# Softmax of a cross-attention: one head in four of the even PSUM banks goes to ScalarE straight from PSUM

### What does this kernel compute?

```python
def xattn(queries, keys, values, Wq, bq, Wk, bk, Wv, bv, Wo, bo):   # N=16, L=64, S=1601, H=16, D=16
    q = (queries @ Wq + bq).reshape(N, L, H, D)
    k = (keys @ Wk + bk).reshape(N, S, H, D)
    v = (values @ Wv + bv).reshape(N, S, H, D)
    sm = jnp.einsum('nlhd,nshd->nlhs', q, k) / math.sqrt(D)
    sm = jax.nn.softmax(sm, axis=1)
    attn = jnp.einsum('nlhs,nshd->nlhd', sm, v).reshape(N, L, H * D)
    return attn @ Wo + bo
...
x = x + xattn(layernorm(x), ctx, ctx, ...)
x = x + ssm(layernorm(x), ...)
x = x + experts(layernorm(x), ...)
```

### Which lines change?

In each even bank the last of the four heads, of both tiles, is left out of DVE's subtraction. ACT makes its exponential straight from PSUM with the negated maximum as the bias, one instruction of 128x64 for each tile, so four per pair. They stand between ACT's exponential of the second odd bank and its exponentials in SBUF, which now have 128x384 instead of 128x512. The count that releases the banks moves from the odd banks' exponential to the new instructions.

```diff
+        def subtracted(r):
+
+            return slice(PH * r, PH * r + PH - 1)
+
...
-                nc.scalar.activation(prob[:, pair_of(p), group_heads(r), :], bank(r), ACT.Exp).then_inc(direct_done, 1)
+                nc.scalar.activation(prob[:, pair_of(p), group_heads(r), :], bank(r), ACT.Exp)
+
+            def exponential_direct(u):
+                p, r = u // 2, 2 * (u % 2)
+                act.wait_ge(sub_ready, u + 1)
+                for e in range(2):
+                    x = PH * e + PH - 1
+                    ins = nc.scalar.activation(prob[:, 2 * p % SLOTS + e, PH * r + PH - 1, :], bank(r)[:, e, PH - 1, :], ACT.Exp,
+                                               bias=minus_max[:, u % 2, x:x + 1])
+                ins.then_inc(direct_done, 1)
 
             def exponential_rest(u):
-                rest = prob[:, pair_of(u // 2), group_heads(2 * (u % 2)), :]
-                act.wait_ge(sub_ready, u + 1)
+                rest = prob[:, pair_of(u // 2), subtracted(2 * (u % 2)), :]
                 nc.scalar.activation(rest, rest, ACT.Exp).then_inc(exp_ready, 1)
...
                 exponential_shifted(2 * i + 1)
+                exponential_direct(2 * i)
+                exponential_direct(2 * i + 1)
                 exponential_rest(2 * i)
                 exponential_rest(2 * i + 1)
...
-                nc.vector.tensor_tensor(prob[:, pair_of(p), group_heads(r), :], bank(r),
-                                        minus_max[:, u % 2, 0:2 * PH].rearrange("p (e h) -> p e h", e=2).unsqueeze(3)
-                                        .broadcast_to([P, 2, PH, L]), ALU.add).then_inc(sub_ready, 1)
+                nc.vector.tensor_tensor(prob[:, pair_of(p), subtracted(r), :], bank(r)[:, :, 0:PH - 1, :],
+                                        minus_max[:, u % 2, 0:2 * PH].rearrange("p (e h) -> p e h", e=2)[:, :, 0:PH - 1]
+                                        .unsqueeze(3).broadcast_to([P, 2, PH - 1, L]), ALU.add).then_inc(sub_ready, 1)
```

### Where does the old version spend its time?

One profiled execution on the slowest core, in us unless ns is written; L12 is line 12 of the kernel. 1 busy time (PEld: TensorE's weight loads), 2 busy tenths in 40 slices (PEclk: granted clock), 3 DMA queues, 4 the chain that ended last, 5 costly groups with the idle time before them and its releaser, 6 DMA issues. The chain is left out here.

```text
span 1501.4 us, 37283 instructions
## 1 busy us (share of the span) xinstructions
PE 1301.9 (87%) x14432; PEld 1000.5 (67%) x14432; DVE 1219.7 (81%) x1682; ACT 1026.0 (68%) x2143; POOL 1100.8 (73%) x1093
## 2 busy tenths in 40 slices
PE   6799999999999999888677777777778969999995
PEld 5788888888888888653333333333335748888884
DVE  4699999999999999967899999999997515666664
ACT  5566666666666666537899999999995215565552
POOL 2798989898989898734799999999996341444431
PEclk9999999999999999999999999999999889999998
DMA  4215131111111110039650300100000062889884
GB/s 136 53 46 142 45 92 46 46 47 45 47 46 46 46 46 9 3 55 231 92 90 3 47 2 5 45 1 1 1 1 1 16 241 95 307 305 315 305 308 139
DMA packets 106873, 133.16 MB, mean 89 GB/s; under 512 B 43274, under 2 KB 97617, under 8 KB 103256
## 3 DMA queue, kind: packets, MB, share of 16 engines
q1 hardware_dynamic: 96872, 61.61, 17.7%
q0 software_dynamic: 9840, 69.36, 13.0%
HBM read 110.47 MB, written 14.49 MB: 83 GB/s over the span
## 5 line engine op out<-in xcount | busy, mean ns | idle before, releaser
L587 POOL TENSOR_TENSOR half<-prob 128x512 f32<-128x512 f32 x208 | 265.8, 1278 | 61.9 <-ACT prob L624 56.4
L1416 DVE TENSOR_TENSOR state<-ps_u,state 128x1024 f32<-128x1024 f32 x252 | 297.3, 1219 | 7.2 <-POOL state L1279 3.2
L742 DVE TENSOR_REDUCE mx<-ps_s 128x16 fp32r<-128x1024 f32 x208 | 244.1, 1215 | 12.5 <-PE ps_s L676 12.5
L1374 PE MATMUL ps_y<-state,cz 128*32 128x256 f32 x2048 | 246.9, 383 | 1.8 <-DVE zs L1396 1.0
L619 ACT ACTIVATE prob<-ps_s 128x512 f32<-128x512 f32 x208 | 125.4, 603 | 146.5 <-PE ps_s L685 146.5
L1374 PEld LDWEIGHTS ps_y<-state,cz 128*32 128x32 f32 x2048 | 108.9, 110 | 105.8 <-issue 29.3
L1356 PE MATMUL ps_u<-x_rows,b_diag 48*128 48x256 bf16 x1024 | 79.0, 274 | 113.0 <-DVE state L1416 105.8
L1295 ACT ACTIVATE ps_a<-A,dt 128x256 f32<-128x256 f32 x378 | 160.3, 465 | 14.8 <-DVE state L1412 14.6
L592 POOL TENSOR_TENSOR quarter<-half 128x256 f32<-128x256 f32 x208 | 153.9, 740 | 16.3
L1879 POOL DMA_INDIRECT w<-in_we_dram,weight_row x54 | 51.1, 947 | 151.9 <-PE e_ps_y L1940 106.2
L1356 PEld LDWEIGHTS ps_u<-x_rows,b_diag 48*128 48x128 bf16 x1024 | 40.0, 94 | 176.4 <-DVE state L1416 157.4
(11 more groups left out here) (265 smaller groups left out, 3536.5 us busy)
## 6 DMA issues: line engine op xcount, KB each, us to landing
raw<-in_ctxT_dram SPq DMA_DIRECT2D x80, 268.0 KB, 2.8
x_rows<-ssm_x SPq DMA_DIRECT2D x96, 64.0 KB
raw<-in_ctxT_dram SPq DMA_DIRECT2D x16, 261.0 KB, 2.8
b_diag<-blank SPq DMA_DIRECT2D x2, 2048.0 KB, 9.1
slot_rows<-blank SPq DMA_DIRECT2D x1, 3483.0 KB, 17.7
xg<-slot_rows SPq DMA_DIRECT2D x27, 128.0 KB
ssm_x<-xp SPq DMA_DIRECT2D x6, 384.0 KB, 3.4
back<-y_slots SPq DMA_DIRECT2D x8, 256.0 KB, 4.5
```

The source lines that it names most:

```text
L587: pool.tensor_tensor(half[:, :, :, :], prob[:, both, heads, 0:L // 2], prob[:, both, heads, L // 2:L], ALU.add)\
L742: nc.vector.tensor_reduce(mx[:, u % 2, :], ps_s[u % 2][:, :, :].rearrange("p r (x l) -> p (r x) l", l=L), AX_X, ALU.max, negate=True).then ...
L1374: ins = nc.tensor.matmul(ps_y[g][col:col + 32, HALF * hh:HALF * (hh + 1)], m["cz"][:, quad % 2, c0:c0 + 32], state[:, g, hh, n, :], start= ...
L1416: nc.vector.tensor_tensor(h, flat(ps_u[k % 2][:, :, :]), h, ALU.add).then_inc(state_ready, 1)
```

### How long did it take before?

| | before |
|---|---|
| time, median of 3 runs | 1501.15 us (1499.22 to 1503.66) |
| the profiled execution: time, span | 1503.09 us, 1501.4 us |
| busy over the whole span: PE, DVE, ACT, POOL | 87%, 81%, 68%, 73% |
| busy from 150 to 200 us (attention) of 50 us: PE, DVE, ACT, POOL | 49.81, 46.14, 34.00, 45.76 us |
| granted TensorE clock there | 1.00 |

### What happened to the run time?

The kernel now needs 2.8% more time.

The change made the kernel slower: 1544.96 us (median of 8 runs, 1542.58 to 1547.18) against 1502.40 us for the kernel before, run on the same chip beside it. The ratio is 1.0284, with a 95% interval from 1.0270 to 1.0298, so 42.6 us more.

A forecast was written before the change was run, and what follows sets the result against it. The prediction took a ring through ScalarE's exponentials in SBUF, GpSimd's sums and VectorE's maxima to bound the attention: 104 pairs x 0.4 to 0.5 us give 42 to 52 us, with a little given back 44 us, so 1545 us, range 1518 to 1570.

The forecast's parts named there:

- ring of the sums: Attention pairs: ScalarE's exponentials in SBUF, GpSimd's sums, VectorE's last sum, maxima, TensorE's shift; passed once in two pairs, 0.45 us per pair.
- What the four instructions cost: ScalarE before its exponentials in SBUF: some 380 ns per new instruction, each holding it 0.26 us, four 1.05 us.
- The slope of 0.5 ns per element: ScalarE's instruction time from 268 to 512 elements, 483 to 604 ns, used to price 64 elements at some 380 ns.
- second path: Odd exponential to next scores: 1.05 us put into a slack of 0.44 us, scores some 0.6 us later.
- The part given back: On the second path, part of the scores' some 0.6 us delay comes back since VectorE is free earlier.
- VectorE's saving: A quarter of two subtractions of 679 ns, at most 0.34 us per pair, mostly turning into longer waiting for GpSimd.
- The way to the other side: ScalarE's idle time before odd exponentials absorbs the new work, VectorE's queue limits: 104 x 0.27 us off, 1473 us; faster 0.07.

### Why was the prediction right in its time and wrong in the path?

**The main cause.** The change puts four small ScalarE instructions, 0.78 us per pair, between the exponential of the second odd bank and two things that come behind it: the release of the PSUM banks to TensorE's next scores, and the exponentials in SBUF that GpSimd's sums wait for. ScalarE has no idle time there (0.0 us before either kind of instruction in the profile). From each of the two a ring goes round, a chain of work that comes back to ScalarE in a later pair. The pair follows the longer ring, and with the change that is the release: TensorE waits 0.41 us for it in nearly every pair, and the pairs grew by 0.41 us on average, 43 us over 104 pairs. With ScalarE's order turned, so that the sums began earlier and the banks were released later, the kernel took 1583.85 us instead of 1544.96 us. The ring of the sums lies close below. With the fourth heads made in SBUF by six small instructions, which hold ScalarE as long (0.77 us), and the banks released ahead of them, the kernel took 1531.15 us, so 28.7 of the 42.6 us were still lost; with the late release put back alone it took 1540.97 us, 9.8 us more. The last 4 us up to the change were not isolated; the change's small instructions end 0.06 us later after the first one's start (0.95 us against 0.89 us), which over 104 pairs would be an estimated 6 us.

**Direction and time: right.** Slower was forecast, at 1545 us; 1544.96 us was measured. That the two agree to 0.1 us is luck: the total hides terms that were off and made up for each other.

**What the four instructions cost: too high.** They were put at 380 ns each, holding ScalarE 0.26 us each, 1.05 us in all; they took 343 ns and held it 0.195 us each, 0.78 us in all. The slope of 0.5 ns per element was drawn between two unlike instructions: key copies of 268 elements with a bias per partition (483 ns) and exponentials of 512 elements without one (604 ns). Between instructions that are more alike the slope is higher: from the new exponentials of 64 elements (343 ns) to the key copies (483 ns), both from PSUM with a bias, it is 140 / 204 = 0.69 ns per element, and between exponentials in SBUF of 32 (239 ns) and 64 elements (268 ns) 0.9. What the sum needed was the time that one holds ScalarE, and that fell from 0.365 us for a key copy to 0.195 us, 0.83 ns per element.

The Trainium skill, "ScalarE: Activation LUTs", section "What ACT_TABLE_LOAD costs", gives 186 ns + 0.833 ns per element for an ACTIVATE with immediate scale and bias, and some 93 ns more for a bias read per partition; by it an estimate for 64 elements is 333 ns with such a bias and 239 ns without. The traces agree roughly: 343 ns from PSUM with the bias, and 268 ns in SBUF without it, where the measured 268 ns decide. No run here changed the bias alone.

**Which ring sets the pace: the step that failed.** The prediction had the sums as the ring that sets the pace: ScalarE's exponentials in SBUF, GpSimd, VectorE's last sum, the maxima, and 0.45 us per pair by way of it. By itself that way costs 28.7 us, or 0.28 us per pair, as the run with the six small instructions and the early release shows. Half of the delay of 0.7 us (0.78 less the 0.08 us by which the exponential in SBUF is shorter) would be 0.35 us, if that ring goes round in two pairs as the prediction had it, and some of that was slack: TensorE's first shift of a pair (the matmul that adds the negated maximum) started 0.28 us after its maximum had ended before the change and 0.06 us after it in that run (medians). With the change it is 0.46 us, so there the maxima hold nothing up.

The release of the banks, which the prediction brought in as a second path that "agrees", is a ring of its own through TensorE's outputs, key products and shift, and the longer one. The prediction's sum for it, 1.05 us less a slack of 0.44 us, put the next scores some 0.6 us later. They started 1.10 us after the second odd exponential did before the change and start 1.57 us after it now (medians of the later pairs), 0.47 us later, and a pair grew by 0.39 us once the first twelve were over. The part given back was not VectorE's saving, as the prediction had it, since undoing that saving cost nothing measurable.

**VectorE's saving: right in the main.** Most of it was forecast to turn into a longer wait for GpSimd. It was put at 0.34 us at most and is 0.27 us. Giving VectorE all eight heads back left the time where it was (ratio 1.0294 against 1.0284, intervals overlapping), and only that wait changed, 62.7 us in place of 84.8 us.

**The way to the other side did not open.** A faster kernel needed ScalarE's idle time before the odd exponentials to take up the new work. That idle time is still there, 117.9 us in 525 us, since the new work stands behind the odd exponentials in ScalarE's order. Part of it could have been used: in the pair near 327 us the first of the two maxima had ended at 328.59 us, and ScalarE stood idle until 329.47 us, while two of the four small exponentials, 0.39 us, need by their operands only that maximum of VectorE's work. No run put them there.

What paced the kernel before the change stays open: TensorE was busy 98.6% of the time from 75 to 600 us, and the ring of the sums was close; no run told the two apart.

### What carries over to other kernels?

Before work is moved to an engine with idle time, look where in its queue the idle time lies and what hangs on the place where the work will stand: here ScalarE was idle 32% of the attention before the change, and none of that lay between the second odd exponential and those in SBUF, where the new work was put. A release that moves behind new work closes a ring through the engine that waits for it; add up that ring in the timeline, and each further one that starts at the same place, for the longest of them is the new time. And price a small instruction from one of its own kind, with the same bias and memory.

### What did the runs show of the hardware?

Most of what a small ScalarE instruction took did not depend on its size: an exponential in SBUF took 268 ns for 64 elements and 239 ns for 32. Issued one behind the other they overlap, so what one holds ScalarE is less: 0.15 us each for four of 64 elements in SBUF (0.59 us), 0.195 us each for four from PSUM with a bias (343 ns alone). Cutting two of those in SBUF in halves brought 0.59 us to 0.77 us, 0.09 us for each cut. The exponential of 384 elements in SBUF took 571 ns behind small ones from PSUM and 528 to 531 ns behind small ones in SBUF; why was not tried.

TensorE's wait for a maximum shows as idle time in the profile only in part: with the six small instructions and the early release the shift started 0.06 us behind its maximum in most pairs, each pair was 0.24 us longer than before once the first twelve were over, and yet TensorE was busy 512.73 of 525 us, against 517.78 before, with 11.1 us put down to the wait on the matmul. Start times told of the wait, the busy share did not.
